# A mixture-of-experts layer and a causal attention layer in one program: queries written to their tiles by three engines, and 1/sum passed through device memory

**Profile.** One profiled execution on the slowest core, in us unless ns is written; L12 is line 12 of the kernel. 1 busy time (PEld: TensorE's weight loads), 2 busy tenths in 40 slices (PEclk: granted clock), 3 DMA queues, 4 the chain that ended last, 5 costly groups with the idle time before them and its releaser, 6 DMA issues.

```text
span 219.9 us, 4225 instructions
## 1 busy us (share of the span) xinstructions
PE 204.2 (93%) x1314; PEld 152.4 (69%) x1314; DVE 157.2 (72%) x471; ACT 132.1 (60%) x373; POOL 52.9 (24%) x140
## 2 busy tenths in 40 slices
PE   7996999859899999999999999999999999999950
PEld 3674799648767686867777686867777686776730
DVE  5788669887994685857586775948576685857485
ACT  2632410527975776868676886777677776867400
POOL 6490002702310420141115113201411320101111
PEclk9999999988999999999999999999999999999995
DMA  5859300000628552981597197359618753300003
GB/s 147 211 132 354 140 1 0 0 0 4 141 50 203 163 118 52 209 232 35 113 250 172 26 203 219 79 109 260 141 22 188 222 118 68 75 3 1 1 7 92
DMA packets 22877, 25.07 MB, mean 114 GB/s; under 512 B 4926, under 2 KB 15303, under 8 KB 22855
## 3 DMA queue, kind: packets, MB, share of 16 engines
q1 hardware_dynamic: 22326, 24.54, 44.3%
q10 hardware_dynamic: 528, 0.26, 0.4%
HBM read 13.26 MB, written 0.52 MB: 63 GB/s over the span
## 4 chain that ended last, share of the span: by engine, by line
PE 83%; DVE 9%; issue 3%; ACT 2%; POOL 1%; POOLq 0%; DVEq 0%; ACTq 0%
PE bank L838 62%; PE bank L1020 16%; PE bank L1053 4%; DVE hidden L597 1%; POOL rstd L374 1%; PE bank L858 1%; ACT hidden L533 1%; DVE q_both L692 1%; DVE score L621 0%; ACT q_both L508 0%; POOLq L60 0%; DVE stats L664 0%; ACT q_one L510 0%; DVE x_sb L794 0%; PE bank L963 0%
## 5 line engine op out<-in xcount | busy, mean ns | idle before, releaser
L758 DVE CUSTOM_DVE_ANT_0 neg_s<-bank,bias_sb,neg_null_now 128x512 f32<-128x512 f32 (+3 forms) x128 | 65.8, 544 | 44.3 <-PE bank L838 44.1
L533 ACT ACTIVATE hidden<-neg_s,neg_max 128x512 f32<-128x512 f32 (+3 forms) x128 | 70.8, 555 | 23.7 <-DVE neg_max L758 23.7
L1020 PE MATMUL bank<-ident,hidden 128*128 128x128 f32 x320 | 48.7, 275 | 0.2 <-ACT hidden L533 0.2
L838 PE MATMUL bank<-k_hi,q_both 128*128 128x512 f32 (+3 forms) x128 | 45.7, 362 | 2.1 <-DVE k_lo L704 1.4
L838 PE MATMUL bank<-probsT,v_sb 128*64 128x512 f32 (+3 forms) x256 | 44.6, 451 | 0.0
L838 PEld LDWEIGHTS bank<-k_hi,q_both 128*128 128x128 f32 x128 | 24.5, 191 | 21.1 <-DVE neg_max L758 17.6
L1020 PEld LDWEIGHTS bank<-ident,hidden 128*128 128x128 f32 x320 | 36.5, 141 | 2.9 <-issue 0.4
L838 PE MATMUL bank<-k_lo,q_one 65*128 65x512 f32 (+3 forms) x128 | 38.1, 328 | 0.0
L254 ACT ACTIVATE probsT<-bank 128x512 f32<-128x512 f32 x40 | 23.7, 593 | 17.4 <-PE bank L1020 17.3
L256 DVE COPY probsT<-bank 128x512 f32<-128x512 f32 x40 | 27.4, 684 | 1.4 <-PE bank L1020 1.4
L838 PEld LDWEIGHTS bank<-k_lo,q_one 65*128 65x128 f32 x128 | 24.8, 194 | 1.0 <-issue 0.2
(11 more groups left out here) (150 smaller groups left out, 273.8 us busy)
## 6 DMA issues: line engine op xcount, KB each, us to landing
bias_sb<-fside_16xSxS_dram SPq DMA_DIRECT2D x8, 512.0 KB, 5.4
q_both<-q_hi SPq DMA_DIRECT2D x28, 128.0 KB, 2.4
q_both<-q_lo SPq DMA_DIRECT2D x28, 128.0 KB, 2.4
q_one<-q_hi SPq DMA_DIRECT2D x28, 128.0 KB, 2.4
bias_sb<-fside_16xSxS_dram SPq DMA_DIRECT2D x8, 384.0 KB, 4.5
bias_sb<-fside_16xSxS_dram SPq DMA_DIRECT2D x8, 256.0 KB, 3.9
bias_sb<-fside_16xSxS_dram SPq DMA_DIRECT2D x8, 128.0 KB, 2.6
wq_sb<-L_cond_Wq_dram SPq DMA_DIRECT2D x1, 512.0 KB, 3.8
```

The costliest lines, as they stand in the source:

```text
L533: nc.scalar.activation(probs[:, b, h, at_t[t]:at_t[t] + w], neg_s[:, (b + i) % 2, off:off + w], ACT.Exp, bias=neg_max[:, b, h * QT + t:h * ...
L758: nc.vector.tensor_tensor_reduce(out=neg_s[:, (b + i) % 2, off:off + w], in0=S_BANK[(b + i) % 2][:, off:off + w], in1=bias_sb[:, par, h, a ...
L838: return nc.tensor.matmul(o, a, b, start=start, stop=stop, skip_group_check=loose)
L1020: last = nc.tensor.transpose(T_BANK[(b + i) % 2][:, cols(c)], probs[:, b, h, at:at + P], ident[:])
```

**Starting point.**

| | before |
|---|---|
| median of 3 runs | 222.15 us (221.29 to 222.44) |
| the profiled execution | 221.59 us, its span 219.9 us |
| TensorE busy | 204.2 us (93%), granted clock 0.981 |
| DVE, ScalarE, GpSimd busy | 157.2, 132.1, 52.9 us |
| transposes of `inv_rep` on TensorE (L1053) | 64 of 273 ns (median) |
| `q_lo` on DVE (L683), `q_hi` on ScalarE (L502), 128x512 | 14 of 683 ns, 14 of 578 ns |
| `inv_wide` on ScalarE (L543) | 15 of 596 ns |
| transfers of the queries | 84 of 128 KB, 2.4 us from issue to landing |

**Reference program.**

```python
q = (xn @ Wq).reshape(b, n, H, DH).transpose(0, 2, 1, 3) * DH ** -0.5   # b 2, n 512, H 16, DH 64
sim = einsum('bhid,bjd->bhij', q, k) + bias                             # one k and v head, a null key in front
sim = where(causal_mask, neg, sim)                                      # and a mask of keys
attn = softmax(sim, axis=-1)
out = einsum('bhij,bjd->bhid', attn, v)
out = out.transpose(0, 2, 1, 3).reshape(b, n, 1024) @ Wo
return layernorm(out, g_out)
```

**Change tried.** The query parts are written by the engines to their final rows, for the next group instead of the next pair. `q_hi`'s copy becomes two instructions of 64 rows on ScalarE, `q_lo`'s two of 64 rows on DVE, and GpSimd makes `q_one` from `q_both` with two copies. The 84 transfers are gone. For 15 of the 16 groups, DVE transposes 1/sum in blocks of 32, SyncE writes it to device memory (128 rows of 128 bytes) and reads it back to `inv_wide` in two transfers, each repeated over 64 rows. `inv_rep`, the four transposes on TensorE and the copy on ScalarE stay for the last group alone. SyncE issues the bias load of the next pair after those transfers of a group's first half, and GpSimd masks the bias (`causal`) after `inverses` of batch 0 instead of at the start of the pair.

```diff
@@ SyncE
-            def copy_queries(p, b):
...
-                for h in range(2):
-                    own = slice(h * D, (h + 1) * D)
-                    for to, rows, part in ((q_both[h], slice(0, D), q_hi), (q_both[h], slice(D, P), q_lo),
-                                           (q_one[h], slice(0, D), q_hi)):
-                        sp.dma_start(to[rows, half(b)].bitcast(f32), part[own, half(b)].bitcast(f32)).then_inc(q_ok[b], 16)
+            def inverse_out(p, b):
+
+                sp.wait_ge(inv_rows_ok, ordinal(p, b) + 1)
+                if p > 0:
+                    sp.wait_ge(inv_in[b], 32 * p)
+                sp.dma_start(inv_dram[b].rearrange("r a i -> a r i"), inv_rows[:, b, :]).then_inc(inv_out[b], 16)
+
+            def inverse_in(p, b):
+
+                sp.wait_ge(inv_out[b], 16 * p + 16)
+                if p > 0:
+                    sp.wait_ge(head_ok, ordinal(p - 1, b) + 1)
                 for h in range(2):
+                    sp.dma_start(inv_wide[h * D:(h + 1) * D, b, :],
+                                 inv_dram[b:b + 1, h * QT:(h + 1) * QT].rearrange("x t a i -> x (t a i)").broadcast_to([D, S])).then_inc(inv_in[b], 16)
@@ SyncE, body(p, par, j)
-                if p + 1 >= PAIRS:
-                    return
                 for b in range(B):
-                    copy_queries(p + 1, b)
-                if p + 2 < PAIRS:
-
-                    sp.wait_ge(neg_ok, NU * ordinal(p, B - 1) + NU)
-                    load_bias(p + 2, par)
+                    one = back(p, b, 1)
+                    by_dma = one and one != (PAIRS - 1, B - 1)
+                    if by_dma:
+                        inverse_out(*one)
+                        inverse_in(*one)
+                    if b == 0 and p > 0 and p + 1 < PAIRS:
+
+                        sp.wait_ge(neg_ok, NU * ordinal(p - 1, B - 1) + NU)
+                        load_bias(p + 1, 1 - par)
@@ GpSimd
+            def queries_one(p, b):
+
+                for h in range(2):
+                    pool.wait_ge(qhi_ok[b], 2 * p - 1 + h)
+                    if h == 1:
+                        pool.wait_ge(qone_ok[b], 2 * p - 1)
+                    pool.tensor_copy(q_one[h][0:D, half(b)], q_both[h][h * D:(h + 1) * D, half(b)].bitcast(f32)).then_inc(qone_ok[b], 1)
+                pool.wait_ge(qone_ok[b], 2 * p)
...
-                if p + 1 < PAIRS:
-
-                    causal(1 - par, j + par)
...
                 for b in range(B):
+                    if following(p, b):
+                        queries_one(*following(p, b))
                     inverses(p, b)
+                    if b == 0 and p + 1 < PAIRS:
+                        causal(1 - par, j + par)
@@ ScalarE
             def queries_hi(p, b, psum):
                 act.wait_ge(q_ps[b], p)
-                if p > 1:
-                    act.wait_ge(q_ok[b], 96 * p - 96)
-                nc.scalar.activation(q_hi[:, half(b)], psum[:], ACT.Copy, scale=float(D) ** -0.5).then_inc(qhi_ok[b], 1)
+                act.wait_ge(s_ps, SLOTS * ordinal(p - 1, b) + SLOTS)
+                for h in range(2):
+                    own = slice(h * D, (h + 1) * D)
+                    nc.scalar.activation(q_both[h][own, half(b)], psum[own, :], ACT.Copy, scale=float(D) ** -0.5).then_inc(qhi_ok[b], 1)
@@ DVE
             def queries_lo(p, b, psum):
 
-                dve.wait_ge(qhi_ok[b], p)
...
+                for h in range(2):
+                    own, other = (slice(k * D, (k + 1) * D) for k in (h, 1 - h))
+                    dve.wait_ge(qhi_ok[b], 2 * p - 1 + h)
+                    nc.vector.scalar_tensor_tensor(out=q_both[h][other, half(b)], in0=psum[own, :], scalar=float(D) ** -0.5,
+                                                   in1=q_both[h][own, half(b)].bitcast(f32), op0=ALU.mult,
+                                                   op1=ALU.subtract).then_inc(qlo_ok[b], 1)
@@ DVE, invert(p, b)
-                nc.vector.reciprocal(inv_sum[:, b, :], full_sum[:, b, :]).then_inc(inv_ok, 1)
+                nc.vector.reciprocal(inv_sum[:, b, 0:R], full_sum[:, b, :]).then_inc(inv_ok, 1)
+                if (p, b) != (PAIRS - 1, B - 1):
...
+                    nc.vector.transpose(inv_rows[:, b, :], inv_sum[:, b, :]).then_inc(inv_rows_ok, 1)
@@ TensorE, body(p, par, j)
-                        if i == 1 and (p + 1 < PAIRS):
-                            pe.wait_ge(wq_split, p + 1)
...
-                            queries(p + 1, b, 1 - par, X_BANK)
-                        if i == 4 and one and not drain:
-                            inverse_wide(*one)
+                        if i == 1 and p < PAIRS and following(p, b):
+                            q, c = following(p, b)
...
+                            queries(q, c, q % 2, X_BANK)
```

More of the change, by code:

```diff
@@ L163, in moe_then_attention_program @@
         full_sum = sb("full_sum", [P, B, R])
-        inv_sum = sb("inv_sum", [P, B, R])
-        inv_rep = sb("inv_rep", [P, B, QT, 2 * D])
+        inv_sum = sb("inv_sum", [P, B, 32])
+        inv_rows = sb("inv_rows", [P, B, 32])
+        inv_rep = sb("inv_rep", [P, QT, 2 * D])
+        inv_dram = nc.dram_tensor("inv_dram", [B, 32, P // 32, 32], f32, kind="Internal").ap()
         inv_wide = sb("inv_wide", [P, B, S])
@@ L185, in moe_then_attention_program @@
         inv_rep_ok, wo_sum_ok = sems("inv_rep_ok wo_sum_ok")
+        inv_out, inv_in = sems("inv_out inv_in", B)
+        inv_zero, inv_rows_ok = sems("inv_zero inv_rows_ok")
         bias_ok, null_now_ok = sems("bias_ok null_now_ok", 2)
@@ L198, in moe_then_attention_program @@
         neg_ok, evac_v, inv_ok, head_ok, result_ok = sems("neg_ok evac_v inv_ok head_ok result_ok")
-        q_ps, qhi_ok, qlo_ok, q_ok = sems("q_ps qhi_ok qlo_ok q_ok", B)
+        q_ps, qhi_ok, qlo_ok, qone_ok = sems("q_ps qhi_ok qlo_ok qone_ok", B)
         x_hi_ok, w_hi_ok, x_lo_ok, w_lo_ok = sems("x_hi_ok w_hi_ok x_lo_ok w_lo_ok")
@@ L226, in lagged, with following @@
             return None if step is None else (*step, i - slots + d * SLOTS)
+        def following(p, b):
+            q, c = (p, 1) if b == 0 else (p + 1, 0)
+            return (q, c) if 0 < q < PAIRS else None
         def ordinal(p, b):
@@ L295, in load_bias @@
                                  bias_view[:, bass.ds(2 * p, 2), t, 0:w]).then_inc(bias_ld[par], 16)
-            def copy_queries(p, b):
-                sp.wait_ge(qhi_ok[b], p)
-                sp.wait_ge(qlo_ok[b], p)
-                sp.wait_ge(s_ps, SLOTS * ordinal(p - 1, b) + SLOTS)
+            def inverse_out(p, b):
[7 more added lines that the diff above has]
+                    sp.wait_ge(head_ok, ordinal(p - 1, b) + 1)
                 for h in range(2):
-                    own = slice(h * D, (h + 1) * D)
-                    for to, rows, part in ((q_both[h], slice(0, D), q_hi), (q_both[h], slice(D, P), q_lo),
-                                           (q_one[h], slice(0, D), q_hi)):
-                        sp.dma_start(to[rows, half(b)].bitcast(f32), part[own, half(b)].bitcast(f32)).then_inc(q_ok[b], 16)
+                    sp.dma_start(inv_wide[h * D:(h + 1) * D, b, :],
+                                 inv_dram[b:b + 1, h * QT:(h + 1) * QT].rearrange("x t a i -> x (t a i)").broadcast_to([D, S])).then_inc(inv_in[b], 16)
             load_bias(0, 0)
@@ L430, in inverses @@
                 pool.tensor_tensor(full_sum[:, b, :], row_sum[:, b, :], null_exp[:, b, :], ALU.add).then_inc(sum_ok, 1)
-                if any_step(p, b, 2):
-                    pool.wait_ge(wide_ps, n - 1)
                 pool.wait_ge(inv_ok, n + 1)
-                pool.tensor_copy(inv_rep[:, b, :, :].rearrange("p t (h d) -> p h t d", h=2),
-                                 inv_sum[:, b, :].rearrange("p (h t) -> p h t", h=2).unsqueeze(3).broadcast_to([P, 2, QT, D])).then_inc(inv_rep_ok, 1)
+                if (p, b) == (PAIRS - 1, B - 1):
+                    pool.tensor_copy(inv_rep[:].rearrange("p t (h d) -> p h t d", h=2),
+                                     inv_sum[:, b, 0:R].rearrange("p (h t) -> p h t", h=2).unsqueeze(3).broadcast_to([P, 2, QT, D])).then_inc(inv_rep_ok, 1)
+            def queries_one(p, b):
[5 more added lines that the diff above has]
+                pool.wait_ge(qone_ok[b], 2 * p)
             def body(p, par, j):
@@ L540, in body @@
                         last, two = back(p, b, 1), back(p, b, 2)
-                        if two and i == 0:
-                            act.wait_ge(wide_ps, ordinal(*two) + 1)
+                        if two == (PAIRS - 1, B - 1) and i == 0:
+                            act.wait_ge(wide_ps, 1)
+                            act.wait_ge(head_ok, ordinal(*two) - 1)
                             nc.scalar.activation(inv_wide[:, two[1], :], X_BANK[:], ACT.Copy).then_inc(wide_ok, 1)
-                        if i == 2 and (p + 1 < PAIRS):
-                            queries_hi(p + 1, b, X_BANK)
+                        if i == 2 and p < PAIRS and following(p, b):
```

(50 more changed lines are left out.)

**After the run.** New time over old: 0.9843, so faster.

The changed kernel took 218.81 us (median of 4 runs, 216.76 to 219.06), against 222.3 us for the kernel before on the same chip (median of 4): a ratio of 0.9843, with a 95% interval of 0.9811 to 0.9876. It is faster by 1.6%, or 3.5 us. One of the four executions of the kernel before, at 224.87 us, was in a slower state of the chip; the median of the other three is 222.15 us, and the difference from it 3.3 us. The profiled execution took 218.94 us, its span was 217.2 us.

What follows compares the result with a forecast made beforehand. The prediction took TensorE to bound the kernel where the change acts. From 222.15 us it took 7.6 us for the transposes and added 1 us for late slots, giving 215.5 us, range 211.5 to 221.5 us.

Steps and rivals of the forecast that it cites:

- TensorE bounds the kernel.: Where the change acts: TensorE busy 204.2 of 219.9 us, chain of waits 83% TensorE, a group about 9.7 us.
- The transposes hold TensorE for 0.42 us, and 0.17 us of issue gap stands ahead of them: 6.3 to 8.9 us in all.: Four `inv_rep` transposes leave TensorE's path in 15 of 16 groups: 0.42 to 0.59 us each, entered as 7.6 us.
- The products of the queries are the same in number, only a group later: On TensorE, the query products keep their number and only move one group later; no time was entered for them.
- A product of 64 rows costs DVE as much as one of 128, and fits into its idle time.: DVE gains 0.69 us in 14 groups and a small transpose; some 0.9 us fits in about 2.7 us waiting a group.
- The 1 us that was given back for late slots: Added DVE work delays one slot's maxima, so 1 us was added back to the forecast time for late slots.
- 1/sum has about eight microseconds.: Between reciprocal and use, 1/sum has about eight microseconds for two transfers of some 2.4 us each.
- The way to the other side: Late bias delays `q_one` 2 us in six pairs, DVE costs 0.3 us a group: about 232 us; slower by over 0.5%: 0.10.
- The transfers that go were waited for by nobody.: The query transfers that the change removes were waited for by nobody; no gain was entered for them.

**Why the prediction was nearly right, and where it was not.**

The main cause is TensorE's time for the four transposes of 1/sum in 15 groups. With only such transposes put back into the changed kernel it took 224.6 us instead of 218.8 us, and the period from group to group went from 9.51 back to 9.91 us. The direction and the mechanism were forecast. The time, 215.5 us, was too low by 3.3 us, though inside the range of 211.5 to 221.5 us. Point by point:

- **"TensorE bounds the kernel."** Right. It had the chain before (83%) and after (75%), and each 0.38 us off its stream came off the period. The period before was 9.89 us by the starts of `headsT`, where the prediction had read about 9.7.
- **"The transposes hold TensorE for 0.42 us, and 0.17 us of issue gap stands ahead of them: 6.3 to 8.9 us in all."** The term was too large. The gap did not go with the transposes: it belongs to whatever follows the products with the values, and now stands ahead of the scores with the same 0.17 us. Between the two traces the period differs by 0.375 us. At 15 groups that is 5.6 us, where the sum had 7.6.
- **"The products of the queries are the same in number, only a group later."** Right in sum, but it moves time from one end of the kernel to the other. Before, one group near the end had no such product and took 9.20 us; after, it has one and takes 9.51 us, though its transposes are gone. In exchange the first group has none, and with TensorE's clock held up in both kernels the changed one is 1.0 us ahead by the first `headsT` (68.32 against 69.32 us). Without that, the slow clock hides this gain.
- **A term that was missing: TensorE's clock.** TensorE waits for tokens between 43 and 47 us, busy for about 1.1 of 4 us in either kernel, and runs at 1.2 GHz for a while: from about 48 to 51 us in the profiled execution of before, from 45 to 59 us in that of after. With products of zeros in those waits the kernel before took 220.6 instead of 222.0 us, and the changed one 216.0 instead of 218.8. So 1.4 us of the gain was lost there, and with the clock held in both kernels the change is worth 4.6 us. Why the slow spell is longer in the changed kernel is open. It is not shown to be an effect of the change: with the queries as before and only 1/sum and the place of the bias load changed, the spell was as long (13.7 us), and the mean granted clock differs between executions of one kernel too (mostly 0.966 to 0.982 before, 0.950 to 0.977 after). The Trainium skill, "TensorE: Matmul & The Clock Gate", section "What's actually happening", has the array's clock gated by how busy the engine was just before. The traces agree as far as they go: idle ahead of the fall, and no fall where the waits were filled.
- **"A product of 64 rows costs DVE as much as one of 128, and fits into its idle time."** Right: 688 ns against 683 ns, DVE's work rose by 15.6 us and its waits for scores fell from 44.1 to 21.7 us. The 1 us that was given back for late slots did not show: with transposes put back the changed kernel has a period of 9.91 us, against 9.89 us before.
- **"1/sum has about eight microseconds."** Right for all groups but one. In the group at 120 us, the reciprocal starts at 120.36 us, the write is issued at 120.89, the two reads at 122.87 and after, 2.9 us to landing, and `headsT` uses it at 129.27. Near the end, where a period is only 6.86 us, the reads were issued at 198.96 us and DVE waited for them, with TensorE's next products 0.30 us behind:

```profile
202.72 0.69 DVE L808 TENSOR_TENSOR headsT<-bank,inv_wide 128x512 f32<-128x512 f32 x1 [1.25 <-DMA inv_wide<-inv_dram]
```

- **The way to the other side: the bias load lands late, GpSimd masks it late, and `q_one`, which GpSimd makes behind it, is late for the scores.** In the group at 120 us it came close and did not happen: GpSimd ended `q_one` at 125.54 us, and the scores that need it began at 125.92, 0.4 us later, without a wait.
- **"The transfers that go were waited for by nobody."** This was true of the kernel before and misled about their worth. With 1/sum sent through device memory while the query copies stayed as transfers, the kernel took 222.15 us, no faster than before. With the bias load also moved behind 1/sum it took 228.0 us, and the chain between 100 and 125 us lay with SyncE. With the queries changed too it is the changed kernel, 218.8 us. The new queries without the new 1/sum took 224.1 us, slower than before. So neither half gains by itself: one takes 5.6 to 5.8 us off TensorE, and the other clears the queue that the first needs.

In sum, from the experiments: the new queries alone cost about 2 us, taking the transposes away gives back 5.8 us, and the difference is near the 3.5 us measured. Of the 2 us, 0.7 are the late group that now has a product; the rest lies ahead of the first `headsT`, where that kernel's profiled execution had 10.2 us of low clock and the one of before 3.4 us, and was not taken apart. Of the 3.3 us by which the forecast was too low, 2.0 are the term for the transposes and 1.4 the clock; the 1 us given back goes the other way, and some 0.9 us is not assigned.

**What to carry to other kernels.**

An instruction that nobody waits for still occupies its queue. Before a new transfer with a deadline is put on a queue, add up what is issued there in one period (here 0.6 us for each transfer, 7 us for twelve) and look at what stands ahead of it (16 KB issued right behind a bias load of 1.25 MB landed after 6.1 us). Price work taken off the limiting engine by the start of the next instruction, not by busy time or the gap ahead of it: the gap stayed here, and 0.42 us by that measure was 0.375 us in the period. And when two executions differ in a stretch that the change hardly touches, look at the granted clock there before looking for a cause in the work, and in more than one execution of each.

**What the runs showed of the hardware.**

- Between 43 and 47 us TensorE was busy for 1.1 to 1.3 of 4 us in six kernels, and its clock then fell, between 44 and 48 us, to 1.2 GHz for 3.4 to 13.7 us. Filling its waits with 13 products of zeros (128x512, bf16) kept it at 2.4 GHz, and took 1.4 us off one kernel and 2.8 us off the other, although it added work to the limiting engine.
- On DVE, 64 rows by 512 cost 688 ns and 128 rows by 512 cost 683 ns; on ScalarE 585 and 578 ns. GpSimd copied 64x512 in 609 ns, and a 128x512 one in 612 ns.
- A write of 128 rows of 128 bytes to device memory kept SyncE waiting 1.6 us on average after its issue (23.8 us in 15 waits) where no query copies shared its queue; right behind a bias load, 6.11 us passed to landing.
